# Batch 0 of the attention begins with the first halves of two head groups, and the last selection rounds of batch 0 move into the attention

### What does this kernel compute?

```python
x = x + attention(layernorm(x))        # x: (4, 1024, 128)
x = x + ffn(layernorm(x))              # 128 -> 512 -> 128, exact gelu

# attention, B=4, S=1024, 16 heads of 8, an index of 4 heads of 64
Q, K = rope(Q), rope(K)
dots = einsum('bthd,bsd->bths', iq, ik)
index_scores = sum(relu(dots) * iw[..., None], axis=2)
masked_scores = where(causal, -1e9, index_scores)
_, top_idx = top_k(masked_scores, 64)
bias = where(top_mask[:, None], 0.0, -1e30)
logits = einsum('bhtd,bhsd->bhts', Q, K) / sqrt(8) + bias
out = einsum('bhts,bhsd->bhtd', softmax(logits), V) @ wo_w.T
```

### What was edited?

- Batch 0 runs its groups in the order (0,0), (1,0), (0,1), (1,1) and on as before, so its first eight steps need only pieces 0 and 1 of the mask; pieces 2 to 5 are turned in steps 5 and 6 instead of 0 and 1.
- The first block no longer ends with the last selection rounds. They stand at the head of the attention's VectorE program, and the plan of the first block's rounds is stretched (its end from 1.05 to 1.2), by which four rounds of the last pair are left instead of one. The plan puts two rounds into the part of the block behind the last rotation, where it put three.
- The parts of the heads get two buffers; the block waits no more for their stores, and the room of the parts is used again for the FFN's inputs.
- The copies of the bound row are issued inside the first block. The heads of batch 0 are loaded from stage 3 on instead of stage 4. GpSimd rotates the last half batch ahead of the low parts of the one before.
- The weighting of the first 8 chunks of batch 1's scores goes from GpSimd to ScalarE.
- The plans of what VectorE and TensorE do between the steps of batches 0 to 2 are moved.

```diff
+STANDARD = [(hg, g) for hg in range(HG) for g in range(GROUPS)]
+ORDERS = [[(0, 0), (1, 0), (0, 1), (1, 1)] + STANDARD[4:]] + [STANDARD] * (B - 1)
+STEPS = [[(hg, g, j) for hg, g in order for j in range(4 * g + 4)] for order in ORDERS]
...
-TURNS = {0: (2, 3), 1: (4, 5)}
+TURNS = [{5: (2, 3), 6: (4, 5)}] + [{0: (2, 3), 1: (4, 5)}] * (B - 1)
...
+SELECT_IN = [(0.16, 1.07), (0.07, 1.03), (0.03, 0.99)]
+LEFT_NORM = 0
...
-    start = windows(0.0, 0.955)
+    start = windows(*SELECT_IN[b])
...
-HEADS_FROM = 4
+HEADS_FROM = 3
...
-FIRST_START, FIRST_END = 0.11, 1.05
+FIRST_START, FIRST_END = 0.10, 1.2
...
-BEHIND_AT = laid_out(BEHIND, 0.0, 0.54)
-AHEAD_AT = laid_out(AHEAD, 0.66, 0.97)
+BEHIND_AT = [laid_out(b, BEHIND, *((0.03, 0.56) if b else (0.18, 0.57))) for b in range(B - 1)]
+AHEAD_AT = [laid_out(b, AHEAD, 0.66 if b else 0.70, 0.97) for b in range(B - 1)]
...
-    def weighed_by_act(self, n):
-
-        return n == 0
+    def weighed_by_act(self, n, c):
+
+        return n == 0 or n == 1 and c in AHEAD
...
                 if m == HEADS_FROM:
 
-                    sp.wait_ge(s_st[0], 16 * 2 * GROUPS)
+                    for e in range(2):
+                        sp.wait_ge(s_stored[e], 16 * 2)
                     sp.wait_ge(s_init, 2)
+                    sp.wait_ge(s_brow, 1)
+                    src = bound["row"][:].rearrange("o (n t) -> o n t", n=1).broadcast_to([1, HL * S // BANK, BANK])
+                    for r in range(2):
+                        for row in (KROWS, HALF + KROWS):
+                            sp.dma_start(q_op[row:row + 1, r].rearrange("o h (n t) -> o (h n) t", t=BANK), src)\
+                              .then_inc(s_bound, 16)
...
-            sp.wait_ge(s_st[0], 16 * 2 * NA)
-            sp.wait_ge(s_st[1], 16 * (NA - 2))
+            sp.wait_ge(s_st, 16 * (NA - 2))
+            sp.wait_ge(s_bound, 16 * BOUND_DMAS)
...
-            for p, r in FIRST_ROUNDS[-1]:
-                sel.select(dve, picks, 0, p, r)
-
...
-                if n:
-                    act.wait_ge(s_st[0], 16 * 2 * n)
+                if n >= 2:
+                    act.wait_ge(s_stored[n % 2], 16 * 2 * (n // 2))
                 act.wait_ge(s_rot, 2 * n + a + 1)
-                nc.scalar.copy(parts[:, a, 0], rot[:, a]).then_inc(s_hi, 1)
+                nc.scalar.copy(parts[:, n % 2, a, 0], rot[:, a]).then_inc(s_hi, 1)
...
                 fill(m, 1)
+                if m == NA:
+                    rotate(m - 1, 0)
+                    rotate(m - 1, 1)
                 if m >= 2:
                     low(m - 2, 0)
                     low(m - 2, 1)
                 fill(m, 2)
-                if 1 <= m <= NA:
+                if 1 <= m < NA:
...
+            def finish_first(exact_maxima):
+
+
+                if exact_maxima:
+                    maxima(0, 0)
+                left = FIRST_ROUNDS[-1]
+                for x, (p, r) in enumerate(left):
+                    if x + 1 == len(left):
+                        if exact_maxima:
+                            maxima(0, 1)
+                        normalise(0, 0)
+                    sel.select(dve, picks, 0, p, r)
+                for v in range(2, NTURN, 2):
+                    take_turned(0, v)
+                if exact_maxima:
+                    maxima(0, 2)
+
             def batch(b, exact_maxima):
                 chain.restart()
                 picks.restart()
+                if b == 0:
+                    finish_first(exact_maxima)
```

More of the change, by code:

```diff
@@ L37 @@
 LOGIT_SCALE = float(DK) ** -0.5
-STEPS = [(hg, g, j) for hg in range(HG) for g in range(GROUPS) for j in range(4 * g + 4)]
+STANDARD = [(hg, g) for hg in range(HG) for g in range(GROUPS)]
+ORDERS = [[(0, 0), (1, 0), (0, 1), (1, 1)] + STANDARD[4:]] + [STANDARD] * (B - 1)
+STEPS = [[(hg, g, j) for hg, g in order for j in range(4 * g + 4)] for order in ORDERS]
+NTH = [{pair: n for n, pair in enumerate(order)} for order in ORDERS]
 CHUNKS = [(i, c, min(BANK, P * (i + 1) - c), d)
           for i in range(TILES) for c in range(0, P * (i + 1), BANK) for d in range(IH // 2)]
-NSTEP, NCHUNK, NPAIR = len(STEPS), len(CHUNKS), 2 * len(STEPS)
+NSTEP, NCHUNK, NPAIR = len(STEPS[0]), len(CHUNKS), 2 * len(STEPS[0])
 assert NSTEP == 2 * NCHUNK == 48
@@ L47, with span, progress @@
 HALF_CHUNKS = 8
-GROUP_END = [k for k in range(NSTEP) if k + 1 == NSTEP or STEPS[k + 1][:2] != STEPS[k][:2]]
-def span(k):
-    _, g, j = STEPS[k]
+GROUP_END = [[k for k in range(NSTEP) if k + 1 == NSTEP or steps[k + 1][:2] != steps[k][:2]] for steps in STEPS]
+LAST_OF = [{hg: k for k, (hg, _, _) in enumerate(steps)} for steps in STEPS]
+def span(b, k):
+    _, g, j = STEPS[b][k]
     t0 = max(P * j, BANK * g)
     return t0, BANK * (g + 1) - t0
+def progress(b):
+    wide = [span(b, k)[1] for k in range(NSTEP)]
+    return [sum(wide[:k]) / sum(wide) for k in range(NSTEP + 1)]
+DONE = [progress(b) for b in range(B)]
 ROUNDS = TOPK // 8
@@ L82, in turned_blocks, with plan_batch @@
     return [(j, max(4 * g, j), 4 * g + 4) for j in (2 * v - 4 * g, 2 * v - 4 * g + 1)]
-def plan_batch():
-    wide = [span(k)[1] for k in range(NSTEP)]
-    done = [sum(wide[:k + 1]) / sum(wide) for k in range(NSTEP)]
-    start = windows(0.0, 0.955)
+SELECT_IN = [(0.16, 1.07), (0.07, 1.03), (0.03, 0.99)]
+LEFT_NORM = 0
+def plan_batch(b):
+    start = windows(*SELECT_IN[b])
     events = {}
-    todo = [(done[k + 1] if k + 1 < NSTEP else 2.0, "norm", n) for n, k in enumerate(GROUP_END)]
-    todo += [(done[GROUP_END[n - 1] - 1] if n else -1.0, "max", n) for n in range(NGRP)]
-    todo += [(done[k], "turn", v) for k, v in NEXT_TURNS.items() if v == 0]
+    todo = [(DONE[b][min(k + 2, NSTEP)] + (0.02 if k + 1 == NSTEP else 0.0), "norm", n)
+            for n, k in enumerate(GROUP_END[b])]
+    todo += [(DONE[b][GROUP_END[b][n - 1]] if n else -1.0, "max", n) for n in range(NGRP)]
+    todo += [(DONE[b][k + 1], "turn", v) for k, v in NEXT_TURNS.items() if v == 0]
     for when, what, n in sorted(todo):
@@ L98, in plan_batch @@
         r = int(ROUNDS * max(when - start[p], 0) / (start[p + 1] - start[p]))
-        events.setdefault((p, min(ROUNDS, r)), []).append((what, n))
+        if b or n > (2 if what == "max" else LEFT_NORM) or what == "turn":
+            events.setdefault((p, min(ROUNDS, r)), []).append((what, n))
     return events
@@ L127, in plan_first, with laid_out @@
     return chunks_at, rounds_at
[L130 to L137, removed]
+EVENTS = [plan_batch(b) for b in range(B - 1)]
+def laid_out(b, chunks, first, last):
     costs = [CHUNKS[c][2] + 150 for c in chunks]
@@ L141, in laid_out @@
         aim = first + (last - first) * sum(costs[:x]) / sum(costs)
-        out[next(k for k in range(NSTEP) if done[k] >= aim)].append(c)
+        out[next(k for k in range(NSTEP) if DONE[b][k + 1] >= aim)].append(c)
     return out
-BEHIND_AT = laid_out(BEHIND, 0.0, 0.54)
-AHEAD_AT = laid_out(AHEAD, 0.66, 0.97)
+BEHIND_AT = [laid_out(b, BEHIND, *((0.03, 0.56) if b else (0.18, 0.57))) for b in range(B - 1)]
+AHEAD_AT = [laid_out(b, AHEAD, 0.66 if b else 0.70, 0.97) for b in range(B - 1)]
 def chunks_of(b, k):
-    out = [(b + 1, c) for c in BEHIND_AT[k]]
+    out = [(b + 1, c) for c in BEHIND_AT[b][k]]
     if b + 2 < B:
-        out += [(b + 2, c) for c in AHEAD_AT[k]]
+        out += [(b + 2, c) for c in AHEAD_AT[b][k]]
     return out
@@ L262, in keep_positive @@
                                   ACT.Relu).then_inc(self.s_relu, 1)
-        if self.weighed_by_act(n):
-            act.wait_ge(self.s_relu, c + 1)
+        if self.weighed_by_act(n, c):
+            act.wait_ge(self.s_relu, NCHUNK * n + c + 1)
             for e in range(2):
@@ L290, in combine @@
             r = self.relu[:, x % 4, 0:wd]
-            if self.weighed_by_act(n):
+            if self.weighed_by_act(n, c):
                 if h:
-                    pool.wait_ge(self.s_weighed, x + 1)
+                    pool.wait_ge(self.s_weighed, 2 * NCHUNK * n + x + 1)
                     if h > 1:
-                        pool.wait_ge(self.s_relu_used, x)
+                        pool.wait_ge(self.s_relu_used, 2 * NCHUNK * n + x)
                     term = self.relu[:, (x - 1) % 4, 0:wd] if h == 1 else dst
@@ L355, in load_head_group, with project_and_select_first @@
             at += DK * n
-def project_and_select_first(nc, t, ident, identb, sel, v_all, iw_all, q_op, k_op, bound, rows, s_init, s_qk):
+def project_and_select_first(nc, t, ident, identb, sel, v_all, iw_all, q_op, k_op, bound, rows, parts, s_init, s_qk,
+                             s_stored, s_bound):
     with ExitStack() as ctx:
@@ L425, in project_and_select_first @@
         s_lo = sem("low_parts_of_heads")
-        s_st = [sem("heads_stored"), sem("index_stored")]
+        s_st = sem("index_stored")
+        s_brow = sem("bound_row_ready")
         s_v = sem("values_copied")
@@ L460, in store @@
                 dst = t[SPLIT[a] + "_parts"][n // 2, :, :, cols].rearrange("p c t -> c p t")
```

(119 more changed lines are left out.)

35 lines of the change are left out of this document (17 added, 18 removed).

### Where does the old version spend its time?

The page is one execution under the profiler, slowest core; times in us unless marked ns, Lnnn a source line. Parts: engine busy times, 40 slices in busy tenths (PEclk is TensorE's granted clock), DMA queues, the critical chain, the costliest instruction groups (busy, mean ns, idle before and its releaser), DMA issues. The chain is left out here.

```text
span 721.6 us, 15829 instructions
## 1 busy us (share of the span) xinstructions
PE 602.5 (84%) x6060; PEld 244.6 (34%) x6060; DVE 486.9 (67%) x1144; ACT 486.8 (67%) x746; POOL 319.1 (44%) x411
## 2 busy tenths in 40 slices
PE   4888788670588988989898988998998898987997
PEld 2433334330223222233222323222223333334775
DVE  5846489969296989869689788698992333431511
ACT  4668886342387887878878877887887676763332
POOL 3558687598276734557663555765000000100100
PEclk9978699886599999999999999999999999998999
DMA  7002225741103073130317312213128314100111
GB/s 213 1 0 88 88 105 158 218 132 45 45 2 79 12 132 93 43 88 2 90 44 134 88 37 54 49 43 88 46 51 138 96 35 104 31 16 4 38 35 45
DMA packets 30688, 50.69 MB, mean 70 GB/s; under 512 B 2928, under 2 KB 22416, under 8 KB 27536
## 3 DMA queue, kind: packets, MB, share of 16 engines
q1 hardware_dynamic: 30608, 49.63, 27.0%
HBM read 36.47 MB, written 13.11 MB: 69 GB/s over the span
## 5 line engine op out<-in xcount | busy, mean ns | idle before, releaser
L1315 ACT ACTIVATE probs<-ps_s 128x1024 f32<-128x1024 f32 (+3 forms) x352 | 268.4, 817 | 44.6 <-PE ps_s L1186 43.0
L333 DVE MATCH_REPLACE8 index<-best,index 128x256 f32<-128x256 f32 (+7 forms) x256 | 187.9, 740 | 0.0
L330 DVE MAX8 best<-index 128x8 f32<-128x256 f32 (+7 forms) x256 | 180.3, 745 | 0.0
L1202 PE MATMUL ps_o<-probs,v_op 128*9 128x512 f32 (+3 forms) x1536 | 160.6, 490 | 5.3 <-ACT out_t L1322 4.8
L1182 PE MATMUL ps_s<-hidden_t,identb 64*64 64x512 bf16 (+3 forms) x1408 | 120.7, 341 | 32.5 <-ACT probs L1315 28.7
L250 PE MATMUL dots_ps<-idx 64*128 64x512 f32 (+3 forms) x384 | 95.3, 575 | 28.1 <-ACT relu L261 26.5
L1186 PE MATMUL ps_s<-q_op,k_op 51*64 51x512 bf16 (+3 forms) x1408 | 116.0, 326 | 0.0
L261 ACT ACTIVATE relu<-dots_ps 128x1024 f32<-128x1024 f32 (+3 forms) x96 | 77.9, 811 | 51.2 <-PE dots_ps L250 44.2
L309 POOL TENSOR_TENSOR index<-index,relu 128x512 f32<-128x512 f32 (+3 forms) x108 | 108.4, 1003 | 9.0
L1182 PEld LDWEIGHTS ps_s<-hidden_t,identb 64*64 64x64 bf16 x1408 | 40.7, 105 | 149.2 <-ACT probs L1315 89.0
L306 POOL TENSOR_SCALAR relu<-relu,iw_cur 128x512 f32<-128x512 f32 (+3 forms) x108 | 64.5, 597 | 54.2 <-POOLq L188 54.2
(11 more groups left out here) (106 smaller groups left out, 649.3 us busy)
## 6 DMA issues: line engine op xcount, KB each, us to landing
q_op<-q_parts SPq DMA_DIRECT2D x32, 192.0 KB
k_op<-k_parts SPq DMA_DIRECT2D x32, 192.0 KB
index_rows<-kept SPq DMA_DIRECT2D x6, 768.0 KB, 3.6
q_op<-q_parts SPq DMA_DIRECT2D x32, 128.0 KB
k_op<-k_parts SPq DMA_DIRECT2D x32, 128.0 KB
q_parts<-parts SPq DMA_DIRECT2D x8, 384.0 KB, 2.5
k_parts<-parts SPq DMA_DIRECT2D x8, 384.0 KB, 2.6
idx<-index_rows SPq DMA_DIRECT2D x6, 512.0 KB, 7.4
```

What stands on the lines that cost most here:

```text
L330: chain.mark(nc.vector.max(self.best[:, e], scores))
L333: chain.mark(nc.vector.match_replace(scores, self.best[:, e], scores, TAKEN))
L1202: last = nc.tensor.matmul(ps_o[VW * hl:VW * hl + DK + 1, t0 - BANK * g:BANK], v_op[:, b % 2, j, HL * hg + hl, :], probs[:, k % PB, hl, 0:w ...
L1315: nc.scalar.activation(probs[:, k % PB, 2 * p:2 * p + 2, 0:wd], pair_banks[(2 * k + p) % banks][:, :, 0:wd], ACT.Exp, scale=LOGIT_SCALE).t ...
```

### How fast was the old version?

| what | us |
|---|---|
| median of 3 timed runs | 719.22 (718.94 to 722.42) |
| profiled execution, its own time | 723.35 |
| its span in the trace | 721.6 |
| PE busy | 602.5 (84%) |
| DVE busy | 486.9 (67%) |
| ACT busy | 486.8 (67%) |
| POOL busy | 319.1 (44%) |

### What did the forecast say?

The prediction took the seam between the blocks as the bound, with TensorE idle for 21.25 us until VectorE finished. Saving 12 us there and giving back 3 left 9 us, forecast as 710 us, range 704 to 717.

### Did it help?

Slower: a run takes 2.2% more time than it did.

The changed kernel takes 736.78 us (median of 4 runs, 734.25 to 737.99), the kernel before 720.08 us on the same chip: a ratio of 1.0216 (1.0182 to 1.025), so 2.2% slower. The profiled execution took 734.25 us, with a span of 732.5 us.

A forecast was written before the change was run, and what follows sets the result against it.

The forecast's parts named there:

- The seam closes by 11 us, the first logits by 12: Between the blocks: the barrier moves from 183 to about 172 us, 11 us, and bound-row copies leave, perhaps 1 us more.
- The four rounds left over hold TensorE for 2 to 3 us: Early batch 0: VectorE's four rounds and masks end at about 192 us; turning pieces 2 to 5 holds TensorE 2 to 3 us.
- A gain of 9 us for the rest of the kernel: Whole kernel: 12 us saved at the seam between the blocks less 3 us given back, 9 us.
- VectorE keeps up to within a few us, as it starts earlier and waits less between: Batch 1's selection on VectorE: starts at about 196 us instead of 199, keeps up with TensorE to within a few us.
- The strongest way to the other side: Next two seams: VectorE keeps its old end of 310, TensorE waits 2 to 4 us at each, about 723 us; slower 0.06.

### Why was the prediction wrong?

The prediction said 710 us (704 to 717), faster with a chance of 0.83; the kernel took 736.8 us against 720.1 us.

**Main cause.** The change also gives VectorE a new plan for its selection in batches 0 to 2, and that plan costs more than the shorter seam between the blocks earns. With the old plan in batches 1 and 2, the old end (0.955) in batch 0 and all else of the change kept, the kernel took 712.8 us, 1.0% under the kernel before (ratio 0.9897, 0.9833 to 0.996), inside the predicted range. So the rest of the change earns 719.1 - 712.8 = 6.3 us, and the plan costs 736.8 - 712.8 = 24.0 us: 10.9 us in batch 0 (723.7 to 712.8 us) and 13.1 us in batches 1 and 2 (736.8 to 723.7 us). In the kernel before, the new plan of batches 1 and 2 by itself costs 14.9 us (719.1 to 734.0 us). In the run of 712.8 us batch 0's plan started at 0.10, between the 0.0 of the kernel before and the 0.16 of the change, so the 10.9 us belong to start and end together.

**The mechanism.** VectorE runs one program: selection rounds for the next batch (4.4 us each in the last pair), and between them the normalisations of the attention's outputs and the copy of the first turned piece of the next batch's mask, each of which waits for TensorE. A plan that says the rounds start later and end later puts fewer rounds ahead of each of those, and more behind the last of them. The first effect is idle time of VectorE: its waits ahead of the reciprocals are 57.8 us in the kernel before, 75.0 us in the changed one and 58.3 us with the plan of the 712.8 us run. The second is the bill: five, four and three rounds stand behind the turned piece instead of two, which is 24, 20 and 15 us of VectorE from that piece to the end of the mask (286.2 to 310.4, 416.4 to 436.2, 539.5 to 554.5 us), while TensorE has 12 to 15 us of work left and then needs the mask. It waits 9.28, 4.42 and 3.52 us.

VectorE works its program off in the order in which it is written. In the changed kernel it stood idle for 5.36 us ahead of a reciprocal at 199.77 us, with all the rounds of batch 1 to do. The scores for the first of them were there, as GpSimd was busy for 0.00 us from 190 to 200 us:

```profile
199.77 0.26 DVE L1448 RECIPROCAL recip<-ps_t 128x16 f32<-128x16 f32 x1 [5.36 <-PE ps_t L1238]
200.06 0.29 DVE L1451 TENSOR_TENSOR rows<-ps_t,recip 128x128 f32<-128x128 f32 x1
200.27 0.61 DVE L343 MAX8 best<-index 128x8 f32<-128x128 f32 x2
```

The Trainium skill, PSUM — Partial Sum Buffer, section Engine vs sequencer instructions, says that ScalarE, VectorE and GpSimd have strict first-in first-out queues. The trace agrees with it in this wait of 5.36 us.

**Step by step.**

- *The seam closes by 11 us, the first logits by 12.* Right in kind, too small: the first logits came 20.0 us earlier (168.96 against 188.99 us). VectorE ended its two rounds at 161.4 us and GpSimd its low parts at 164.3, where 168 to 170 and 172 were expected. The prediction took the last rotation to stay at 164.5 us on VectorE; it ended at 152.6 us, because TensorE ended its last projections at 151.3 us instead of 163.3. Two waits of the kernel before were gone from the way there. ScalarE had waited 8.39 us for a store of the heads' parts, up to 137.84 us, and TensorE 4.95 us behind it, and the parts now have a second buffer; and ScalarE had waited 2.73 us for GpSimd's weighting, up to 154.44 us, and TensorE 2.62 us behind it. No run separates the two.
- *The four rounds left over hold TensorE for 2 to 3 us.* Too small: the wait was 5.62 us, up to 188.47 us. TensorE came early, at 182.9 us instead of 191, and VectorE less so: the four rounds and the masks began at 167.5 us and ran to 188.4, 20.9 us with a normalisation and its wait of 1.62 us among them.
- *A gain of 9 us for the rest of the kernel.* With the plan of the 712.8 us run the first turned piece of the next batch is taken at 289.0 instead of 299.3 us, 10.3 us earlier, and the span is 711.1 us against 721.6. In the medians 6.3 us arrive. This part of the sum held in size, in part by luck: both of its terms were too small, the 12 us gained (20.0) and the 3 us given back (5.6), and the errors have opposite signs.
- *VectorE keeps up to within a few us, as it starts earlier and waits less between.* This is the step that failed. VectorE was free for the selection of batch 1 at 194.4 us, but waited 5.36 us for a reciprocal, and its first round began at 200.27 us, where about 196 was expected and the kernel before has 199.16. It waited more on the way too (75.0 us in all against 57.8), and its mask of batch 1 was begun at 309.14 us, 0.5 us later than before, while TensorE had come for it at 301.1. The forecast counted how much VectorE had to do and not where in its program the new plan puts it, though that can be counted from the plan: with (0.16, 1.07), (0.07, 1.03) and (0.03, 0.99) the turned piece stands behind 3, 4 and 5 of the last pair's eight rounds, where it stood behind 6.
- *The strongest way to the other side: VectorE keeps its old end and TensorE waits 2 to 4 us at the next two seams, 723 us.* This is what happened: the selection ended at 310.4 us, and the two waits were 4.4 and 3.5 us. All outcomes slower than half a per cent had together been given 0.06. The wait of 9.3 us at the end of batch 0 is part of this way, as it is what TensorE had gained and lost again there. The price was too low: batches 1 and 2 took 10.1 us more in the trace (125.8 + 118.3 against 119.0 + 115.0 us) and not the 4 that lead to 723, and the time was 14 us beyond the 723.

**What the waits cost beyond their length.** The granted clock falls in or behind each. These stretches are of the changed kernel, around the ends of batches 0, 1 and 2, with two single microseconds among them:

```profile
290.00:300.00 10.00, 7.76 (x115) 2.69 (x115) 10.00 (x16) 6.81 (x13) 5.39 (x7) 1.00 0.18 49
300.00:310.00 10.00, 0.83 (x16) 0.14 (x8) 9.96 (x16) 2.00 (x3) 0.00 (x0) 0.60 0.48 110
310.00:320.00 10.00, 8.63 (x90) 3.84 (x94) 2.97 (x11) 4.15 (x9) 0.32 (x1) 0.71 0.01 2
...
313.00:314.00 1.00, 1.00 (x12) 0.77 (x8) 0.00 (x0) 0.00 (x0) 0.00 (x0) 0.50 0.08 16
...
316.00:317.00 1.00, 0.91 (x11) 0.12 (x9) 0.81 (x4) 0.35 (x1) 0.00 (x0) 1.00 0.00 0
...
435.00:445.00 10.00, 8.40 (x86) 3.87 (x86) 4.70 (x19) 3.11 (x7) 0.00 (x0) 0.66 0.27 68
...
555.00:565.00 10.00, 8.92 (x114) 3.55 (x114) 1.45 (x4) 4.94 (x10) 0.00 (x0) 0.85 0.99 129
```

and these of the kernel of 712.8 us at the end of its batch 0:

```profile
290.00:300.00 10.00, 8.60 (x119) 2.79 (x115) 10.00 (x14) 6.80 (x13) 6.69 (x8) 1.00 0.10 28
300.00:310.00 10.00, 7.47 (x110) 3.18 (x110) 5.12 (x24) 7.26 (x13) 0.27 (x1) 1.00 0.53 120
```

TensorE stood idle from 301 to 310 us and then worked through most of the next ten at a mean clock of 0.71. The same turning of eight 128x128 blocks took 1.04 us there, at a clock of 0.50, and 0.62 us at 1.00 in the kernel of 712.8 us:

```profile
302.23 0.62 PE L1150 MATMUL ps_t<-identb,hidden 128*128 128x128 bf16 x8
```

The stretch of 435 to 445 us, behind the wait of 4.42 us, has 0.66, and that of 555 to 565 us, behind the wait of 3.52 us, 0.85. The Trainium skill, TensorE: Matmul & The Clock Gate, Part 1, names two states of the clock, 1.2 and 2.4 GHz. The trace agrees: the single microseconds read 0.50 and 1.00, and the values between them are means over stretches that hold both.

**What stays open.** The spans of the profiled runs differ by 10.9 us (732.5 and 721.6), while the medians differ by 16.7 us. The profiled execution of the kernel before was 3.3 us over its median (723.35 against 720.08), that of the changed kernel 2.5 us under its own (734.25 against 736.78). Why executions of one kernel differ by so much stays open. The four of the changed kernel have spans of 732.5 to 736.2 us with mean clocks of 0.937 down to 0.927, but the kernel before has spans of 717.2 and of 722.2 us at the same 0.945, so the clock alone doesn't account for it. How much of the 13.1 us in batches 1 and 2 is clock and how much is waiting was not separated either. It wasn't tried either which of the change's other parts (the copies of the bound rows, the second buffer of the parts, the weighting on ScalarE) brings how much of the gain at the seam.

### What carries over to other kernels?

When one engine runs work of two kinds in one fixed order, a plan of that order is a cost of its own. Count what stands behind the last wait of the engine that delivers, and compare it with what the engine that needs the result still has to do: here each round too many was 4.4 us. After closing a gap elsewhere look at the next hand-over between the same two engines first, as the 20.0 us gained at the first logits had come to nothing at the mask of the next batch, 309.14 against 308.64 us. Change the schedule in a run of its own.

### What was not expected of the hardware?

A wait of TensorE of 3.5 to 9.3 us costs clock as well as time: behind the wait of 4.42 us its clock was 0.66 over the ten microseconds from 435 us, behind that of 9.28 us 0.71 over those from 310 us, behind that of 3.52 us 0.85 over those from 555 us. The new plan of batches 1 and 2 put into the kernel before added waits of 7.9 us to the trace, 10.6 us to its span and 14.9 us to the median; which part of the difference is clock, no run shows.
